# Gather of the pairs ahead of the last row scatters, and the first expert tile's start among the tie operations

**Trace summary.** The page is one execution under the profiler, slowest core; times in us unless marked ns, Lnnn a source line. Parts: engine busy times, 40 slices in busy tenths (PEclk is TensorE's granted clock), DMA queues, the critical chain, the costliest instruction groups (busy, mean ns, idle before and its releaser), DMA issues. The chain is left out here.

```text
span 1446.4 us, 47134 instructions
## 1 busy us (share of the span) xinstructions
PE 1317.0 (91%) x15562; PEld 1185.8 (82%) x15563; DVE 1022.5 (71%) x3422; ACT 707.7 (49%) x1306; POOL 623.1 (43%) x838
## 2 busy tenths in 40 slices
PE   5699999999999999999999999601999999999996
PEld 4688888888888888888888888501999999999996
DVE  6367777687777577677777777466577777777775
ACT  0356656556656556565655755350344443443442
POOL 6215444354454354444454454366233333333332
PEclk9699999899999899899999999855899999999998
DMA  7222322222222222223222221670111111111110
GB/s 170 78 54 52 72 65 50 62 63 53 69 68 47 65 56 60 55 64 64 51 68 63 67 67 28 145 196 0 30 44 40 44 45 39 43 42 38 41 45 26
DMA packets 70862, 87.72 MB, mean 61 GB/s; under 512 B 15098, under 2 KB 60676, under 8 KB 70833
## 3 DMA queue, kind: packets, MB, share of 16 engines
q1 hardware_dynamic: 58882, 70.72, 20.3%
q0 software_dynamic: 11952, 16.65, 3.9%
HBM read 52.47 MB, written 18.81 MB: 49 GB/s over the span
## 5 line engine op out<-in xcount | busy, mean ns | idle before, releaser
L586 POOL TENSOR_TENSOR gpause<-neghalf 128x1 f32<-128x1 f32 x120 | 22.9, 191 | 400.4 <-DVE OT L1678 224.4
L1416 DVE TENSOR_REDUCE MX<-ST 108x4 f32<-108x468 f32 x288 | 167.3, 635 | 16.8 <-PE ST L978 13.3
L714 ACT ACTIVATE PR<-ST 117x1296 f32<-117x1296 f32 x96 | 120.2, 1252 | 119.6 <-PE ST L1011 119.6
L1025 PE MATMUL Y<-V,PR 117*54 117x17 f32 x4608 | 139.9, 207 | 5.4 <-DMA V<-VT 4.9
L1025 PEld LDWEIGHTS Y<-V,PR 117*54 117x54 f32 x4608 | 130.3, 136 | 17.5 <-DMA V<-VT 6.0
L878 ACT CAST HTH<-TX 128x384 fp32r<-128x384 f32 x176 | 75.7, 482 | 134.6 <-PE TX L1219 134.6
L912 PE MATMUL G<-WEH,imgH 121*108 121x194 f32 x512 | 139.8, 273 | 0.3 <-DVE WP L1351 0.3
L912 PE MATMUL G<-WEH,imgL 121*108 121x194 f32 x512 | 133.4, 260 | 0.0
L912 PE MATMUL G<-WEL,imgH 121*108 121x194 f32 x512 | 133.3, 260 | 0.0
L866 ACT ACTIVATE HS<-HX 128x768 f32<-128x768 f32 x89 | 72.3, 812 | 114.2 <-PE HX L1208 114.2
L631 POOL TENSOR_TENSOR imgL<-img,imgH 121x1568 fp32r<-121x1568 f32 x32 | 114.0, 3564 | 30.2 <-DVE XN L1393 29.5
(11 more groups left out here) (273 smaller groups left out, 3543.9 us busy)
## 6 DMA issues: line engine op xcount, KB each, us to landing
img<-in_x SPq DMA_DIRECT2D x32, 741.1 KB
scratch<-dispatched SPq DMA_DIRECT2D x92, 102.0 KB, 1.9
V<-VT SPq DMA_DIRECT2D x32, 258.2 KB
W<-in_w SPq DMA_DIRECT2D x4, 1152.0 KB
W<-in_w SPq DMA_DIRECT2D x8, 576.0 KB, 10.1
V<-VT SPq DMA_DIRECT2D x32, 129.1 KB
WS<-in_wtok SPq DMA_DIRECT2D x5, 726.0 KB
V<-VT SPq DMA_DIRECT2D x32, 100.4 KB
```

What stands on the lines that cost most here:

```text
L714: nc.scalar.activation(PR[:, j % 2, :, :, :, :, :].rearrange("p m o g s q -> p m (o g s q)"), ST[0:KW, :, 0:8 * QB], ACT.Exp).then_inc(a_e ...
L1025: last = mm(Y[64 * s:64 * s + QB, (HD + 1) * h:(HD + 1) * (h + 1)], PR[:, j % 2, h % HG // 2, s, h // HG, h % 2, :], V[:, 2 * j + s, (HD + ...
L1416: v.tensor_reduce(M[:, u, :, r, :], ST[0:2 * QB, r, 0:4 * KW].rearrange("p (t g k) -> p t g k", t=2, g=2), AX_X, ALU.max, negate=True).the ...
```

**Starting point.**

| what | value |
|---|---|
| time, median of three executions (lowest to highest) | 1438.87 us (1436.68 to 1441.73) |
| the profiled execution's own time | 1448.23 us |
| its span, mean granted TensorE clock | 1446.4 us, 0.942 |
| busy TensorE / VectorE / ScalarE / GpSimd | 91% / 71% / 49% / 43% |
| granted clock, 968 to 1005 us (search) | 0.50 |
| granted clock, 1005 to 1018 us (ties, first layer of tile 0) | 0.50 |
| granted clock, 1018 to 1026 us, and 1026 to 1446 us | 0.77, then 0.99 |
| share of the 16 DMA engines busy, 930 to 968 us | 0.91 |
| VectorE's own splits of weights | end at 964.07 us |
| GpSimd before its first fetch of `GATE` | idle for 10.75 us, to 1010.00 us |
| one tile of the expert loop in its steady part | 4.71 us |

**Task.**

```python
probs = softmax(xf @ switch_w + switch_b)          # 10368 tokens, 8 experts
prob_max, routes = max(probs), argmax(probs)
capacity = int(1.25 * N / E)                       # per expert, ranked by prob_max
keep = rank_in_expert < capacity                   # ties broken by order
h = gelu(einsum('ecd,edf->ecf', buf, w1) + b1, approximate=False)
o = einsum('ecf,efd->ecd', h, w2) + b2
y = where(keep, o[routes, dest], xf)
out = y * prob_max
```

**Patch.** GpSimd's program issues the last image's pair scatters (`find`), then the gather of the pairs, and only then the last image's three row scatters. VectorE's copy of ones into `XMTH` moves ahead of its splits of weights; the normalisation of tile 0 moves ahead of the tie operations, those of tiles 1 and 2 among them, and the two low parts of the turned tiles among the last of them. TensorE turns tile 0 ahead of the tie matmuls, runs tile 0's first layer and tile 1's turn behind these, and then the two transposes that give `GATE`. ScalarE's first gelu gets a wait on those transposes, and TensorE's first turn of hidden values one on the copy of `GATE`. Some small tiles of the search move to other addresses in `arena`.

```diff
-        lower = arena[0:NT, 1300:1300 + NT]
+        lower = arena[0:NT, 1800:1800 + NT]
...
+            def rows():
+                for j in range(3):
+                    gp.indirect_dma_start(XS[:, :], bass.IndirectOffsetOnAxis(ap=SLI[0:ROWS[j], j:j + 1], axis=0),
+                                          ROW[0:ROWS[j], j, :], None, bounds_check=DUMMY - 1,
+                                          oob_is_err=False).then_inc(s_scat, 16)
             def scatter(a, last_one=False):
                 gp.wait_ge(d_row, a + 1)
                 hold()
                 if last_one:
                     find(a)
-                for j in range(3):
-                    gp.indirect_dma_start(XS[:, :], ...).then_inc(s_scat, 16)
-                if not last_one:
+                else:
+                    rows()
                     find(a)
...
             gp.indirect_dma_start(PT, None, PXS.rearrange("(k n) w -> k (n w)", n=128),
                                   bass.IndirectOffsetOnAxis(ap=GI[0:NT, 0:1], axis=0),
                                   bounds_check=DUMMY // 128, oob_is_err=False).then_inc(s_px, 16)
+            rows()
...
             turned(0, 0)
             turned(1, 1)
+            act.wait_ge(p_gate, 1)
             gelu(0, 0)
...
             def hidden_turn(k):
                 pe.wait_ge(a_gelu, k + 1)
-                if not (isinstance(k, int) and k == 0):
+                if isinstance(k, int) and k == 0:
+                    pe.wait_ge(d_lim, 1)
+                else:
                     pe.wait_ge(d_ht, 2 * k)
...
+            turn(0, 0)
+            pe.wait_ge(d_cn, TAU_STEPS + 1)
+            mm(TX2[0:NT, 0, 0:1], same[0:NT, 0:NT], CN[0:NT, :], start=True, stop=True)
+            mm(TX2[0:NT, 0, 1:2], lower, TIES, start=True, stop=True).then_inc(p_cnt, 1)
             pe.wait_ge(d_split, DVE_PARTS)
             pe.wait_ge(g_split, len(parts) - EXPERTS - DVE_PARTS)
             pe.wait_ge(d_tab, 1)
-            turn(0, 0)
+            layer1(0, 0)
             turn(1, 1)
-            layer1(0, 0)
+            pe.wait_ge(d_key, 1)
+            for n in range(2):
+                last = nc.tensor.transpose(TX2[:, 0, 128 * n:128 * n + NT], GT[:, n, :], ident[0:NT, 0:NT])
+            last.then_inc(p_gate, 1)
...
+            normal(0, 0, 0)
             v.tensor_scalar(GE, PX, TAUL[0:NT, 0:1], 0.0, ALU.is_gt, ALU.add, accum_out=CN[0:NT, :])
             v.tensor_scalar(EQT, PX, TAUL[0:NT, 0:1], 0.0, ALU.is_equal, ALU.add, accum_out=TIES).then_inc(d_cn, 1)
             dve.wait_ge(d_cn, TAU_STEPS + 1)
+            normal(1, 1, 0)
+            normal(2, 2, 0)
             link(v.tensor_tensor_scan(KEY, ones[0:NT, :], EQT, 0.0, ALU.mult, ALU.add))
             dve.wait_ge(p_cnt, TAU_STEPS + 1)
...
             link(v.tensor_tensor(KEY, KEY, GE, ALU.add))
+            low_parts(0, 0)
             link(v.tensor_tensor(GT[:, 0, :], KEY, PX, ALU.mult))
             v.tensor_tensor(GT[:, 1, :], PX, GT[:, 0, :], ALU.subtract).then_inc(d_key, 1)
+            low_parts(1, 1)
             dve.wait_ge(p_gate, 1)
             v.tensor_copy(GATE[:, 0:NT, :], TX2[:, 0, 0:256].rearrange("p (w n) -> p n w", w=2)[:, 0:NT, :]).then_inc(
                 d_lim, 1)
```

More of the change, by code:

```diff
@@ L275, in build @@
         QD = arena[0:HC, 0:4 * T].rearrange("p (s g t) -> p s g t", s=2, g=2)
-        lower = arena[0:NT, 1300:1300 + NT]
[L278 to L281, removed]
+        lower = arena[0:NT, 1800:1800 + NT]
+        IN1, IN2, IN3 = (arena[0:NTP, 1900 + n * EXPERTS:1900 + (n + 1) * EXPERTS] for n in range(3))
+        COL = arena[0:NTP, 1948:1950]
+        P128 = arena[0:NTP, 1950:1951]
+        TIES = arena[0:NT, 1952:1953]
         GE, EQT, KEY = (arena[0:NT, 2048 + n * 128:2048 + n * 128 + 128] for n in range(3))
@@ L617, in scatter @@
                     find(a)
-                for j in range(3):
-                    gp.indirect_dma_start(XS[:, :], bass.IndirectOffsetOnAxis(ap=SLI[0:ROWS[j], j:j + 1], axis=0),
-                                          ROW[0:ROWS[j], j, :], None, bounds_check=DUMMY - 1,
-                                          oob_is_err=False).then_inc(s_scat, 16)
-                if not last_one:
+                else:
+                    rows()
                     find(a)
@@ L1176, in _ @@
                 mm(TX2[0:NT, 0, 0:1], same[0:NT, 0:NT], CN[0:NT, :], start=True, stop=True).then_inc(p_cnt, 1)
[L1178 to L1184, removed]
             def turn(k, u):
@@ L1607, in _ @@
             v.memset(GATE[:, NT:NTP, :], 0.0)
+            link(v.tensor_copy(cut(XMTH[HC:HC + 1, :, :, :].rearrange("p v c n -> p (v c) n")),
+                               ones[HC:HC + 1, :].unsqueeze(1).broadcast_to([1, 4, 128])))
             for n, (high, low, weights) in enumerate(parts[0:DVE_PARTS]):
@@ L1631, in _ @@
                     count_step(n * 9 + m, PX, ALU.is_ge, ALU.is_ge, TAUL)
[L1635 to L1648, removed]
             MOE = 2
@@ L1679, in combine @@
                     d_out, 1)
-            link(v.tensor_copy(cut(XMTH[HC:HC + 1, :, :, :].rearrange("p v c n -> p (v c) n")),
-                               ones[HC:HC + 1, :].unsqueeze(1).broadcast_to([1, 4, 128])))
             v.memset(pause[:, :], 0.0).then_inc(d_y, 1)
-            for k in range(3):
-                normal(k, k, 0)
             def low_parts(k, w):
@@ L1693, in low_parts @@
                                  XMTH[0:HC, w, :, :], ALU.subtract).then_inc(d_xl, 1)
+            normal(0, 0, 0)
+            v.tensor_scalar(GE, PX, TAUL[0:NT, 0:1], 0.0, ALU.is_gt, ALU.add, accum_out=CN[0:NT, :])
+            v.tensor_scalar(EQT, PX, TAUL[0:NT, 0:1], 0.0, ALU.is_equal, ALU.add, accum_out=TIES).then_inc(d_cn, 1)
+            dve.wait_ge(d_cn, TAU_STEPS + 1)
+            normal(1, 1, 0)
+            normal(2, 2, 0)
+            link(v.tensor_tensor_scan(KEY, ones[0:NT, :], EQT, 0.0, ALU.mult, ALU.add))
+            dve.wait_ge(p_cnt, TAU_STEPS + 1)
+            link(v.tensor_scalar(INC[0:NT, :], TX2[0:NT, 0, 0:1], -1.0, float(CAP), ALU.mult, ALU.add))
+            link(v.tensor_tensor(INC[0:NT, :], INC[0:NT, :], TX2[0:NT, 0, 1:2], ALU.subtract))
+            link(v.scalar_tensor_tensor(KEY, KEY, INC[0:NT, 0:1], EQT, ALU.is_le, ALU.mult))
+            link(v.tensor_tensor(KEY, KEY, GE, ALU.add))
             low_parts(0, 0)
+            link(v.tensor_tensor(GT[:, 0, :], KEY, PX, ALU.mult))
+            v.tensor_tensor(GT[:, 1, :], PX, GT[:, 0, :], ALU.subtract).then_inc(d_key, 1)
             low_parts(1, 1)
+            dve.wait_ge(p_gate, 1)
+            v.tensor_copy(GATE[:, 0:NT, :], TX2[:, 0, 0:256].rearrange("p (w n) -> p n w", w=2)[:, 0:NT, :]).then_inc(
+                d_lim, 1)
             def four(it):
```

**Outcome.** About level: a run takes 0.47% less time than it did.

| | kernel before | changed kernel |
|---|---|---|
| median of 20 executions | 1439.01 us | 1432.20 us |
| lowest to highest | 1431.36 to 1447.01 us | 1423.85 to 1442.41 us |
| ratio, 95% interval | | 0.9953 (0.9933 to 0.9972) |
| span of the profiled execution, granted clock | 1446.4 us, 0.942 | 1426.9 us, 0.953 |

The changed kernel is 6.8 us faster at the median; the interval goes from 4.0 to 9.6 us. The two profiled executions lie 19.5 us apart, which is more than the change did, so the traces are compared stage by stage.

What follows compares the result with a forecast made beforehand. Bound: a serial chain between last image and expert loop, with TensorE busy behind it. Gather 2.3 us plus ties 4.0 us, about 6.3 us, less 0.3 us for the clock, gave 1432.9 us, range 1430.0 to 1437.0.

Steps and rivals of the forecast that it cites:

- The ties: Search's end to first gelu, 12.2 us: tie operations on VectorE fit beside TensorE's path; 4.0 us gained.
- The second case: Same stretch, with the 1.28 us table load starting behind the new wait: 3.6 us gained instead of 4.9.
- The gather: Gather issued ahead of the last row scatters waits only for the pair scatters: 2.3 us gained, at most 2.9.
- the prediction's own rows: Profile rows cited for the gather: issued at 962.67 us, landing 4.66 us later; a row scatter landing in 4.3 us.
- The clock: Allowance for TensorE's clock in the forecast time: 0.3 us taken off the gain.
- the way to slower: TensorE idles ahead of the hidden turn, keeping half clock two tiles longer, about 4.7 us each: 1442 us; slower 0.04.
- Splits of weights and row loads: Later row scatters delay the weight splits by some 3 us, which GpSimd's idle 10.75 us covers.
- The sum: Gains of gather and ties together: about 6.3 us, before 0.3 us taken off for the clock.

Runs made afterwards that it cites:

- second trace: Kernel before and changed kernel, both unaltered, run once more side by side on one chip: changed against before 0.9964 (0.9929 to 0.9999), 5.3 us less.

**Why the prediction was right in its size and wrong in one of its two gains.**

**Main cause.** The changed kernel is faster (0.9953, interval 0.9933 to 0.9972, which is 4.0 to 9.6 us) because the first tile's turn and first layer run beside the tie operations instead of behind them. From the search's end to the first turn of hidden values the three traces with the old order of the ties took 13.07 to 13.13 us, the four with the new order as it stands 9.16 to 9.54 us: 3.5 to 4.0 us saved. The stage is shorter by this part of the change alone: with the row scatters put back ahead of the gather it took 9.44 us. That this is what the time lost is argued from its place, on a serial path behind which TensorE is busy to the end (412.49 of the last 424.50 us); no other stage that the change touches became shorter, but the time of that kernel with the row scatters put back does not show the gain, as told under the sum.

**The ties: predicted 4.0 us, right in size.** The prediction took the 12.2 us from the search's end to the first gelu down to 7.3, or to 8.6 with the table load of the gelu function behind ScalarE's new wait on the last transposes, and settled between the two. The second case is what came: the trace shows 8.29 us (993.25 to 1001.54), 3.9 us less than before, and the load of 1.28 us lies in the chain of waits. The new wait was not the one that ended last: the transposes ended at 999.99 us, and the load started at 1000.25 us, 0.01 us behind ScalarE's copy of the second turned tile, whose turn the new order puts behind the first layer. With the load moved into ScalarE's idle time while the first layer ran, the stage took 8.09 us instead of 9.16 to 9.54. The page "ScalarE: Activation LUTs" of the Trainium skill, under "What ACT_TABLE_LOAD costs", puts the load at about 1283 ns whatever the set; the trace agrees with its 1.28 us.

**The gather: predicted 2.3 us, wrong; no gain shows.** The prediction held that the gather stood behind the issue of the last row scatters and that the pairs land 4.3 us after their issue, so that moving it ahead of them would bring the search forward. The step that failed is this landing. In the four executions with the new gather order and the weights' loads in place GpSimd stood idle for 4.96 to 7.52 us behind the last pair scatter, and went on 6.0 to 8.5 us after that scatter's start. The 4.3 us were read from a row scatter issued when the DMA engines had partly emptied (share 0.48 from 960 to 965 us); the pairs flew under the tail of the weights' loads (0.89 from 955 to 960 us). The same reading in the second trace of the kernel before gives 5.8 us (977.94 to 983.73). In the old order the row scatters' issues had filled the time up to 6.0 us behind the last pair scatter's start (955.58 to 961.60), and two of three traces with it still show GpSimd idle behind them, 1.50 and 2.56 us. So the landing set the gather's start in the new order and in these two. In the first trace of the kernel before, the landing is not seen: the issues ended 6.0 us behind that start, about as late as the earliest landing with the new order. From the last pair scatter to the search the old order took 12.03 to 13.28 us and the new one, with the loads in place, 12.11 to 13.81. With the new gather order alone in the kernel before, the time was 0.9998 (0.9946 to 1.0049), too wide an interval to tell 2.3 us from nothing. Nor do the prediction's own rows give 2.3 us: a landing of the gather near 965.5 us against 967.33 before is 1.8 us, and the rest stood for a sooner landing, for which it had no row.

**Why the pairs land late is settled in part.** With the second layer's weights held back until the pairs had landed, and the DMA engines at a share of 0.02, the wait was still 3.42 us, and the landing came 4.40 us after the last pair scatter's start. The loads thus account for 1.5 to 4.1 us of the wait, as far as one execution can tell; what the rest consists of is not shown. The page "DMA: Bandwidth & Descriptors" of the Trainium skill says, under "Anatomy of one DMA — SWDGE (gpsimd) path", that most of a transfer's fixed time, which it puts at about 2.0 us, is the wait until the last byte is confirmed as landed. No run here separates that wait, and the 3.42 us measured are more than the page's whole figure. Nor does every scatter take as long: in the changed kernel's first trace ScalarE went on 2.53 us after the start of the last row scatter (956.55 to 959.08), at a DMA share of 0.34.

**The clock: 0.3 us taken off, and two more tiles at half clock, about 4.7 us each, named as the way to slower.** The slower way did not come; the 0.3 us cannot be read off by itself. The kernel before entered the first tile at a granted clock of 0.50, the lower level of 1.2 GHz. In the changed kernel's first trace the clock rose to 1.00 (2.4 GHz) at the end of the first layer, near 999.3 us, fell back to 0.50 near 1002.7 us, after TensorE had idled for 2.42 us and begun the first turn of hidden values, and was at 1.00 again from about 1006.2 us; in its second trace it stayed at 0.50 into the tile. From one turn of hidden values to the next, along the chain of waits, the first tile took 6.63 us before and 6.49 us in the changed kernel (7.18 us in its second trace), and the next tile ran at 1.00 in both first traces. Both orders pay for part of one tile at the lower level, and neither for two more.

**Splits of weights and row loads: predicted to come some 3 us later and to be covered; covered they were.** Row scatters went out later, from 953.94 us on, behind the gather, and ScalarE waited for them until 959.08 us. That is 15.49 us behind the last pair scatter, where the kernel before had 8.92: 6.6 us later, and 5.5 us in the second pair of traces. Even so GpSimd was still idle for 10.09 us ahead of its first copy of `GATE` (10.75 before).

**The sum.** The prediction said 1432.9 us and the median was 1432.2, but 2.3 us of its 6.3 do not exist. What the stages show is some 4 us, the lower edge of the measured interval. The rest of the 6.8 us at the median is not put down to any part of the change. Executions of one program differ by more: the kernel before reached its last pair scatter at 955.58 us in one trace and at 973.29 in another. That the time agreed so closely with a sum that is wrong in one term is luck, and a total with this spread cannot judge the terms. One time goes against the account: with the row scatters put back ahead of the gather, so that the new order of ties and first tile stood alone, the stage was 3.6 us shorter, yet the ratio was 1.0026 (0.9983 to 1.0069); why it did not show in the time stays open.

**What to carry to other kernels.**

When a transfer stands behind other issues on one queue, look for what it waits for as well: if an operand's landing ends last, the issues ahead of it are free, and moving them turns their time into idle time. A landing time is read under the DMA load that the transfer will meet, and from more than one execution, not from the nearest row. When one side of a serial hand-over is moved into the shadow of another, ask what had been hidden in the old shadow (here a table load of 1.28 us) and move it too; and compare stages between traces, never spans, where executions of one program differ by more than the gain.

**What the runs showed that was not expected.**

The same loop of the same program ran at 4.71 us a tile in one execution and at 4.67 us in another, over the whole loop, at a granted clock of 0.99 to 1.00; over 88 tiles that is some 4 us, as much as the change brought. Which of the two comes does not depend on the kernel: each of the two programs showed both.

With the table load moved into ScalarE's idle time, the trace shows more than the 1.28 us. TensorE then idled 1.10 us ahead of the first turn of hidden values instead of 2.42, and the whole first tile ran at full clock, by the stretches of the kernel with the early load (first line) and of the changed kernel (second line), each from the first turn of hidden values to about the next, the granted clock third from the end:

```profile
1035.50:1040.50 5.00, 5.00 (x33) 4.71 (x34) 2.65 (x6) 1.93 (x4) 1.53 (x6) 1.00 0.02 3
```

```profile
1002.40:1008.70 6.30, 6.29 (x32) 6.21 (x33) 2.56 (x6) 1.93 (x4) 0.93 (x4) 0.73 0.01 3
```

The first tile took 5.14 us there against 6.49 us. It is one execution, so it shows that this can happen and not that it always does.
